# Seven late weight loads moved from the start of the first expert layer to places between its block scatters

**Profile.** The page is one execution under the profiler, slowest core; times in us unless marked ns, Lnnn a source line. Parts: engine busy times, 40 slices in busy tenths (PEclk is TensorE's granted clock), DMA queues, the critical chain, the costliest instruction groups (busy, mean ns, idle before and its releaser), DMA issues. The chain is left out here.

```text
span 1368.7 us, 20295 instructions
## 1 busy us (share of the span) xinstructions
PE 1031.5 (75%) x7861; PEld 812.4 (59%) x7861; DVE 574.0 (42%) x1399; ACT 378.4 (28%) x848; POOL 221.7 (16%) x216
## 2 busy tenths in 40 slices
PE   7897887816987567983599669737995989617994
PEld 7475575413644467973599635436995455517994
DVE  0674844484125966544122264331224245521222
ACT  0434533202324312330243320201221234402220
POOL 0101960111000000023222100011221000141221
PEclk9998898856995678985799879857998889657997
DMA  9400000210020000007844369006442810016443
GB/s 371 117 1 1 1 0 3 46 24 23 0 67 0 0 1 2 4 12 166 257 142 145 116 136 201 7 17 201 144 147 70 181 24 2 1 41 203 143 157 105
DMA packets 55630, 112.30 MB, mean 82 GB/s; under 512 B 6536, under 2 KB 36608, under 8 KB 55408
## 3 DMA queue, kind: packets, MB, share of 16 engines
q1 hardware_dynamic: 39456, 86.80, 23.3%
q0 software_dynamic: 5856, 13.20, 2.8%
q10 hardware_dynamic: 10224, 11.01, 2.6%
HBM read 91.08 MB, written 19.91 MB: 81 GB/s over the span
## 5 line engine op out<-in xcount | busy, mean ns | idle before, releaser
L1972 PE MATMUL psum<-moe_w,moe_hidden 128*128 128x192 f32 x552 | 99.4, 331 | 0.0
L251 PE MATMUL psum<-ident,normed 128*96 128x128 f32 (+1 forms) x168 | 37.1, 361 | 75.3 <-DVE normed L242 60.3
L1972 PEld LDWEIGHTS psum<-moe_w,moe_hidden 128*128 128x128 f32 x552 | 88.6, 190 | 2.9
L2048 DVE TENSOR_SCALAR moe_rows<-psum 128x192 f32<-128x192 f32 x46 | 16.5, 358 | 166.2 <-PE psum L1972 166.2
L1921 POOL DMA_INDIRECT returned_rows<-moe_rows,moe_goes_to x46 | 48.8, 1060 | 186.9 <-DVE moe_rows L2048 186.9
L1957 PE MATMUL psum<-moe_rowsT,moe_w 128*128 128x128 f32 x552 | 72.2, 282 | 6.7 <-ACT moe_rowsT L1997 6.7
L251 PEld LDWEIGHTS psum<-ident,normed 128*96 128x96 f32 (+1 forms) x168 | 23.1, 165 | 87.2 <-DVE normed L242 47.8
L1957 PEld LDWEIGHTS psum<-moe_rowsT,moe_w 128*128 128x128 f32 x552 | 69.9, 198 | 8.0 <-ACT moe_rowsT L1997 7.2
L2033 DVE COPY moe_w<-experts_w 128x1158 f32 (+1 forms) x46 | 35.0, 763 | 51.5 <-issue 29.2
L2019 ACT ACTIVATE moe_hidden<-psum,moe_w 128x128 f32<-128x128 f32 x138 | 38.2, 375 | 60.7 <-PE psum L1962 60.7
L1941 PE MATMUL psum<-ident,moe_rows 128*128 128x128 f32 x46 | 15.0, 326 | 48.2 <-DMA moe_rows<-block_rows 48.2
(11 more groups left out here) (462 smaller groups left out, 2298.6 us busy)
## 6 DMA issues: line engine op xcount, KB each, us to landing
moe_w<-moe_w_dram SPq DMA_DIRECT2D x46, 576.0 KB, 3.8
switch_w<-switch_w_dram SPq DMA_DIRECT2D x23, 576.0 KB, 3.9
block_rows<-zero_row SPq DMA_DIRECT2D x3, 2219.5 KB, 13.5
experts_w<-moe_w_dram SPq DMA_DIRECT2D x2, 2304.0 KB, 18.0
experts_w<-moe_w_dram SPq DMA_DIRECT2D x6, 768.0 KB, 22.7
experts_w<-switch_w_dram SPq DMA_DIRECT2D x1, 4608.0 KB, 35.6
experts_w<-switch_w_dram SPq DMA_DIRECT2D x3, 1536.0 KB, 39.0
patches<-patches_dram ACTq DMA_DIRECT2D x8, 512.0 KB, 11.8
```

The costliest lines, as they stand in the source:

```text
L251: last = pe.transpose(jobs.bank(key)[0:n, i * P:(i + 1) * P], self.XN[:, 2 * q + i, lo:lo + n], self.c.ident[:, :])
L1972: last = pe.matmul(c.bank[2 * u][:, 0:D], hid[b % 2][:, m, :], r2[b % RING2][:, m, :], start=(m == 0), stop=(m == FT - 1))
L2048: nc.vector.tensor_scalar(xs[:, b, 1:1 + D], c.bank[2 * (b % RING)][:, 0:D], 1.0, None, ALU.mult).then_inc(s["outputs_taken"], 1)
```

**Starting point.**

| what | value |
| --- | --- |
| time, median of 3 runs | 1371.18 us (1369.88 to 1373.51) |
| profiled execution: own time / span of its trace | 1370.42 us / 1368.7 us |
| PE / DVE / ACT / POOL busy, share of the span | 75% / 42% / 28% / 16% |
| first expert layer, 678 to 779 us: PE busy of 101 us, granted clock | 97.03 us, 1.00 |
| its opening, 652 to 678 us: PE busy of 26 us, granted clock, DMA share | 13.34 us, 0.64, 0.88 |
| opening of the last expert layer, 1226 to 1252 us: PE busy of 26 us, granted clock, DMA share | 12.43 us, 0.59, 0.60 |

**Computes.**

```
p        = softmax(x @ gate_w.T)                 # 1024 tokens, 8 experts
top 2    -> experts e, weights g (normalised)
out[t]   = sum over the two e of  g * (gelu(x[t] @ w1[e] + b1[e]) @ w2[e] + b2[e])   # 192 -> 768 -> 192
```

**Patch.** load_next was a function that GpSimd called once, ahead of its loop over the blocks. It is now a tuple of seven weight names, and GpSimd issues the load of the b-th name right behind the scatter of block b; from block 7 on the slice is empty. Order, sizes and queue of the seven loads stay. The kernel it is put on has 128-column products in an inverse of an earlier layer, which the diff doesn't touch.

```diff
-def experts_in_blocks(c, name, block_expert, K, E, func, b1=False, affine=None, meanwhile=None, load_next=None):
+def experts_in_blocks(c, name, block_expert, K, E, func, b1=False, affine=None, meanwhile=None, load_next=()):
...
             @block.gpsimd
             def _(pool):
-                if load_next:
-                    load_next(pool)
                 for b in range(BLOCKS):
                     if b in first_group_of:
                         pool.wait_ge(s["numbered"], first_group_of[b] + 1)
                     pool.wait_ge(s["outputs_taken"], b + 1)
                     at = bass.IndirectOffsetOnAxis(ap=goes_to[:, b:b + 1], axis=0)
                     nc.gpsimd.indirect_dma_start(c.returns, at, xs[:, b, 1:1 + D], None).then_inc(soft["returned"], 16)
+                    c.load_weights(pool, load_next[b:b + 1])
...
-    def load_rest(queue):
-        c.load_weights(queue, TTT_LATE + LATE)
...
     top2_ffn(c, "moe1", c.tile["moe1_gate"], ACT.Gelu, 1e-9, norm, True, c.tile["moe1_b2"],
-             load_experts_in_route=lambda sp: load_experts(c, sp, "moe1", 8, b1=True), load_next=load_rest)
+             load_experts_in_route=lambda sp: load_experts(c, sp, "moe1", 8, b1=True), load_next=TTT_LATE + LATE)
```

More of the change, by code:

```diff
@@ L2059, in top2_ffn @@
 def top2_ffn(c, name, router, func, eps, then, b1=False, b2=None, affine=None, load_experts_in_route=None,
-             load_next=None):
+             load_next=()):
     nc = c.nc
```

**Estimate beforehand.** The prediction took the first expert layer's opening as the bound, where ScalarE issues five chunk loads before copying the turned rows TensorE needs. 4.9 less 0.8 gave about 4.1 us, so 1367.1 us, range 1364.5 to 1369.6.

**Outcome.** About level: a run takes 0.46% less time than it did.

The changed kernel took 1365.40 us (median of 9 runs, 1361.03 to 1367.78) against 1371.18 us before (median of 9, 1366.09 to 1374.76). The ratio is 0.9954, 95% interval [0.9933, 0.9974], so it is faster by 0.3% to 0.7%, or 3.6 to 9.2 us of 1371.18.

A forecast was written before the change was run, and what follows sets the result against it.

The forecast's parts named there:

- 4.9 us: First expert layer's opening: gain from moving the seven late loads, before 0.8 us is taken off.
- 0.8 us for the slower clock: First expert layer, first product to first output: an earlier start spends more products at the lower clock, giving back 0.8 us.
- 3.6 to 5.3 us: First expert layer's opening: ScalarE's issuing shrinks by this much, and the first product moves by about as much.
- two sizes in the sum: First expert layer's opening: issuing shorter by 3.6 to 5.3 us, and 0.8 us given back before first output.
- the issuing mechanism: First expert layer's opening: ScalarE issues five chunk loads before copying turned rows; without late loads this takes 3.6 to 5.3 us less.
- The way to the other side: Blocks 4 to 11: TensorE waits about 1 us in each of seven, ending about 1374 us; slower by over 0.3%: 0.04.

**Why the prediction was right, and which of its terms were off.**

The prediction said that the first expert layer's opening was held because ScalarE issues five chunk loads before it copies the first turned rows, that the seven late loads made this issuing long, and that moving them would save 4.9 us, less 0.8 us for the slower clock: 4.1 us, 1367.1 us in all. (The 4.9 has no row of its own; it is close to the 4.83 us by which the last expert layer's first product came sooner; the middle of its own 3.6 to 5.3 us would be 4.5.) Measured were 1365.4 us, 5.8 us less than before, with an interval of 3.6 to 9.2 us.

**Main cause.** The late loads on GpSimd's queue held ScalarE in the issuing of its chunk loads; with them gone from that moment it issued the five in 5.04 us instead of 11.52, the first hidden product started 5.71 us after the first issue instead of 12.20, and the whole stage ended 6.60 us earlier by that measure. It was shown from both sides. With the late loads left at the start and three of the five chunks given to SyncE, the first product also came after 5.41 us. With four of the seven late loads put back at the start, the issuing was long again, 13.62 us. With all seven sent in one burst behind the first scatter the time was 1365.81 us, a ratio of 0.9939 where one by one gave 0.9954: that they come late counts, not that they are spread.

**What holds the issuing.** While GpSimd's, SyncE's and ScalarE's queues had work, they moved nearly the same number of packets (185, 192 and 205 in 5.8 us), and ScalarE's are the small ones: its queue moved 0.16 MB in that time, and about twice as much per microsecond where only two had work. The hold did not grow with the bytes put on GpSimd's queue: the issuing took 5.04 to 6.63 us with no late loads there, 8.32 with the smallest 12%, nearly all moved within it (0.29 MB), 13.62 with 64% and 11.52 with all. In the last two that queue had moved 1.18 and 0.86 MB when ScalarE was free, and still had work, so what was left on it held nothing. What releases ScalarE was not found. Its last issue ended after its queue had moved 0.69 to 1.00 MB (930 to 1,327 packets), which looks like a limit on what may be outstanding; but at 0.70 MB (939 packets) the kernel before was held on, and the changed kernel was released at 0.69. That the same late bytes would hold ScalarE as long from another queue is not ruled out either: put on SyncE's queue, they were not moved while ScalarE was issuing.

**The step that was off: two sizes in the sum.** The prediction took the issuing without late loads from the last expert layer and the switch layer (6.19 and 7.95 us), for a saving of 3.6 to 5.3 us; the profiled run of the changed kernel saved 6.48. And it took off 0.8 us because, from first product to first output, the last layer needed 9.83 us and the first 9.06. The changed kernel needed 8.95, so that term was zero, and its reason, that an earlier start spends more products at the lower clock, does not hold. In the changed kernel the first twelve products took 2.88 us (granted clock 0.52, the 1.2 GHz level) and the next twelve 0.94 us (1.00, 2.4 GHz). With all seven loads in one burst behind the first scatter the second twelve took 1.65 us (0.50), and that kernel needed 9.79 us. With 64% of the late bytes put back the first product came later than in any other run, 14.31 us after the first issue, and still the second twelve took 1.65 us, and first product to first output 9.77. Nor does TensorE's pause ahead of its first product decide: it was 0.19 us in the changed kernel and 6.72 us before, both with fast second twelves, and 1.37 and 6.90 us in the two with slow ones. These are the second twelve of the kernel before and of the one with 64% put back:

```profile
670.34 1.00 PE L1962 MATMUL psum<-moe_rowsT,moe_w 64*128 64x128 f32 x12
```

```profile
677.60 1.65 PE L1962 MATMUL psum<-moe_rowsT,moe_w 64*128 64x128 f32 x12
```

What sets the moment at which the clock rises stays open.

Both sizes vary from run to run. Where GpSimd's queue had no late loads in this opening and ScalarE issued all five chunks, the issuing took 5.04, 6.63 and 6.25 us in three kernels (one by one, in one burst, on SyncE's queue), and the first output came 6.60, 4.16 and 4.43 us earlier than before. So 4.1 us was the low end of what the stage gives; the issuing mechanism was right. The profiled run of the changed kernel had the shortest of these openings, and the 11.52 us before, too, is one profiled execution: how much of the 6.60 us is the change and how much the execution, these traces do not say. The interval of the times, 3.6 to 9.2 us, holds all three.

**The way to the other side** was that late transfers among the expert-weight loads would make TensorE wait about 1 us in each of seven blocks. They did not: first output to last scatter took 99.17 us before and after, with TensorE busy 98.50 us in both. It took 99.17 us even with 2.4 MB in one burst.

**What was passed over.** The prediction gave no reason why late loads lengthen another engine's issuing; it only compared two openings. The DMA view of the trace before already held part of it, in the packet counts by queue.

**What to carry to other kernels.**

An engine that issues loads and also computes can be held by a queue that is not its own; look at how long its issue instructions take and what stands behind them in its program. Keep transfers that nobody needs soon off a separate queue while a queue of small packets is on the critical path. Here it was enough to send them behind the first block's scatter, some 17 us after the first chunk issue instead of 1.3. Moving the held issues to another engine frees the first one but hands on the hold: here it came back as a 3.81 us wait for a later chunk.

**What the runs showed of the hardware.**

- Queues that all had work shared the DMA engines by packets, not by bytes: 202, 201 and 200 packets in 6 us for 0.86, 0.77 and 0.15 MB; with two queues 488 and 501 in 6.5 us for 1.94 and 0.38 MB.
- A DMA issue instruction can hold its engine for long: with the late loads at the start on GpSimd's queue the longest of ScalarE's five issues took 9.42 us, in three kernels without them there 2.94 to 4.53 us, and the median one 0.53 us. SyncE's issues of 576 KB expert weights in 4 KB packets took 0.34 to 0.39 us each in the same stretch.
- The same program's opening moved between executions: the first chunk issue came at 655.3 to 663.2 us in eight profiled runs whose code up to there is the same, and the time from the stage's last scatter to the end of the span was 583.6 to 594.9 us.
